# Preparing the weights of a gated cross-attention block: from the opening to between the chunks of attention

**Trace summary.** The page is one execution under the profiler, slowest core; times in us unless marked ns, Lnnn a source line. Parts: engine busy times, 40 slices in busy tenths (PEclk is TensorE's granted clock), DMA queues, the critical chain, the costliest instruction groups (busy, mean ns, idle before and its releaser), DMA issues.

```text
span 1640.2 us, 35700 instructions
## 1 busy us (share of the span) xinstructions
PE 1541.1 (94%) x14916; PEld 1147.6 (70%) x14916; DVE 1210.7 (74%) x2664; ACT 991.5 (60%) x1409; POOL 974.6 (59%) x490
## 2 busy tenths in 40 slices
PE   6799999989999999998899999998989999999878
PEld 4377777764667777785567777777556777778645
DVE  5788888845788888863688888884478888887255
ACT  5677777763157777774317777776414777777321
POOL 0588888850048888882007888885102888889300
PEclk9799999999999999999999999999999999999979
DMA  9112222211012221221002122221100122221000
GB/s 322 54 55 67 62 67 68 65 24 43 1 42 59 71 59 55 66 55 54 1 1 66 55 66 65 66 68 33 43 1 23 55 74 64 70 55 21 4 1 12
DMA packets 85185, 87.44 MB, mean 53 GB/s; under 512 B 58656, under 2 KB 76288, under 8 KB 85024
## 3 DMA queue, kind: packets, MB, share of 16 engines
q1 hardware_dynamic: 79456, 79.65, 17.0%
q10 hardware_dynamic: 5568, 5.51, 1.2%
HBM read 70.46 MB, written 1.84 MB: 44 GB/s over the span
## 4 chain that ended last, share of the span: by engine, by line
PE 82%; DVE 11%; ACT 4%; issue 3%; DMA 0%; POOL 0%; POOLq 0%; DVEq 0%; SPq 0%
PE o_ps L1054 26%; PE sc_ps L1032 24%; PE sc_ps L955 15%; PE a_ps L1006 7%; PE a_ps L955 5%; DVE sc_ps L788 2%; ACT p_f L528 2%; DVE xn L731 2%; DVE o_f L770 1%; PE o_ps L1006 1%; PE a_ps L1010 1%; DVE q_all L720 1%; PE sc_ps L970 1%; PE o_ps L1178 1%; DMA q_all<-in_wqT 0%
## 5 line engine op out<-in xcount | busy, mean ns | idle before, releaser
L426 POOL TENSOR_TENSOR p_hl<-p_f,p_hl 125x896 f16<-125x896 f32 x384 | 720.5, 1891 | 467.5 <-ACT p_f L528 464.2
L1054 PEld LDWEIGHTS o_ps<-keys,p_hl 125*128 125x128 f16 x9216 | 547.0, 97 | 88.5 <-POOL p_hl L426 21.1
L1054 PE MATMUL o_ps<-keys,p_hl 125*128 125x129 f16 (+4 forms) x9216 | 577.3, 213 | 11.6 <-ACT o_f L540 7.6
L1032 PE MATMUL sc_ps<-q_all,keys 128*125 128x448 f16 x2304 | 543.9, 357 | 13.9 <-ACT p_f L528 13.9
L788 DVE SCALAR_TENSOR_TENSOR sc_ps<-sc_ps,mask_c,shift_b 125x896 f32<-125x896 f32 x384 | 444.3, 1157 | 96.3 <-PE sc_ps L1032 84.4
L523 ACT ACTIVATE p_hl<-sc_ps 125x896 f16<-125x896 f32 x384 | 352.2, 917 | 258.0 <-DVE sc_ps L788 258.0
L731 DVE CUSTOM_DVE_ANT_0 xn<-a_ps,mask_b 128x500 f32<-128x500 f32 x609 | 395.5, 674 | 73.3 <-PE a_ps L1006 50.1
L1032 PEld LDWEIGHTS sc_ps<-q_all,keys 128*125 128x125 f16 x2304 | 296.5, 137 | 123.9 <-ACT p_f L528 25.5
L528 ACT ACTIVATE p_f<-sc_ps 125x896 f32<-125x896 f32 x384 | 350.9, 914 | 0.0
L1006 PE MATMUL a_ps<-keys,q_all 128*128 128x500 f16 x609 | 231.3, 381 | 6.9 <-DVE maxes L731 2.5
L632 ACT ACTIVATE p_f<-sc_ps 128x448 f32<-128x448 f32 x56 | 30.4, 543 | 211.6 <-PE sc_ps L955 211.6
(11 more groups left out here) (141 smaller groups left out, 1285.0 us busy)
## 6 DMA issues: line engine op xcount, KB each, us to landing
ct_f<-in_ctxT SPq DMA_DIRECT2D x32, 750.0 KB, 4.2
c_f<-in_ctx SPq DMA_DIRECT2D x32, 750.0 KB
mask_u<-in_maskT SPq DMA_DIRECT2D x32, 187.5 KB
q_all<-in_wqT SPq DMA_DIRECT2D x2, 1024.0 KB, 9.4
keys<-in_wo SPq DMA_DIRECT2D x2, 1024.0 KB, 10.7
p_f<-in_x ACTq DMA_DIRECT2D x4, 448.0 KB, 3.7
xg<-in_x ACTq DMA_DIRECT2D x4, 448.0 KB, 3.9
out<-xg ACTq DMA_DIRECT2D x4, 448.0 KB, 3.2
```

Of the source, the lines that this page charges most:

```text
L426: nc.gpsimd.tensor_tensor(p_hl[0:SP, k % NPB, 1, :], p_f[0:SP, k % 2, :], p_hl[0:SP, k % NPB, 0, :], ALU.subtract).then_inc(p_ready, 1)
L1032: mm = nc.tensor.matmul(sc_ps[k % 2][0:SP, a, 0:HALF], ct[u][kp][:, keys_k], q_all[:, b % GB, qp, a * HALF:(a + 1) * HALF], start=n_pass = ...
L1054: mm = nc.tensor.matmul(o_ps[:, bank, at:at + c1 - c0], p[:, q], cv[u][0:SP, k, c + c0:c + c1], start=k == 0 and t in (0, 3) and n == 0, s ...
```

**Old kernel.**

- median of 3 runs: 1643.05 us (1641.69 to 1644.5)
- profiled execution: 1641.89 us, span 1640.2 us
- PE busy: 1541.1 us (94%)
- DVE busy: 1210.7 us (74%)
- ACT busy: 991.5 us (60%)
- POOL busy: 974.6 us (59%)
- chain that ended last: PE 82%, DVE 11%, ACT 4%, issue 3%
- granted TensorE clock, mean: 0.977

**Computes.**

```python
# x: 32 x 56 x 256, ctx: 32 x 1500 x 128, 16 heads of 128, 8 key heads, all float32
h = layernorm(x)
q = (h @ Wq);  k = ctx @ Wk;  v = ctx @ Wv          # key heads repeated twice
attn = softmax(where(mask, q @ k.T / sqrt(128), -inf))
x = x + tanh(g_xattn) * ((attn @ v) @ Wo)
X = layernorm(x)                                     # 8 experts of 176, top 2, and a shared part of 352
s = sigmoid(X @ gate_w.T);  w = s of the top 2 of (s + bias), divided by their sum
y = sum_e w_e * (silu(X @ W1_e) * (X @ W3_e)) @ W2_e + (silu(X @ sw1.T) * (X @ sw3.T)) @ sw2.T
out = x + tanh(g_ffn) * y
```

**Change tried.** The opening makes M alone; the first transposition of x stands behind its sixth head, and the first keys are split between its last ones. The maximum turns of batch 0 stand between the queries, three at a time, as soon as the queries that they read are there. N is made in eight turns of two heads each, in chunks 4, 7, 8 and 10 of batches 0 and 1. w1, w3 and w2 are cut into 12 parts; each takes two slots, of chunks 7 to 11 of batches 2 to 6: ACT scales the part in the first and makes its high part in the second, POOL makes the low part in the second. (Before, the low part of w1 was DVE's.) TensorE waits for them at the router of the first group. The raw w3 and w2 pass through a buffer of their own, and the transfers are issued behind the loads of batches 0, 5, 6 and 7. Core of the diff:

```diff
+PART_SLOTS = [(i, k) for i in range(2, GB - 1) for k in range(7, NC)]
+MIX_SLOTS = [(i, k) for i in range(2) for k in (4, 7, 8, 10)]
+X_AFTER = 5
+FIRST_AFTER = [4, 6, 8, 11, 13, 15, 15]
...
         room3 = w2_both[:].rearrange("p u t n -> p (u t n)").bitcast(F32)
-        room4 = p_hl[:].rearrange("p u v q -> p (u v q)").bitcast(F32)
...
         w1_f = room3[:, 0:KD * HID].rearrange("p (k n) -> p k n", k=KD)
-        w3_f = room4[:, 0:KD * HID].rearrange("p (k n) -> p k n", k=KD)
...
-        w2_f = [keys[:, 1, :].bitcast(F32)[:, 0:NHA * D].rearrange("p (t n) -> p t n", t=NHA),
-                o_f[:].rearrange("p j d -> p (j d)")[:, 0:(NH - NHA) * D].rearrange("p (t n) -> p t n", t=NH - NHA)]
-        w2_parts = [(w2_f[0], slice(0, NHA)), (w2_f[1], slice(NHA, NH))]
+        w3_f = [stage[:, 0:HID], room3[:, NH * D // 2:NH * D // 2 + HID]]
+        w2_f = stage[:, :].rearrange("p (t n) -> p t n", t=NH // 2)
...
+        halves_of = (slice(0, PART), slice(PART, HID))
+        parts = [(w1_f[:, k, at], [w[:, k, at] for w in w1_hl], 1) for k in range(KD) for at in halves_of]
+        parts += [(w3_f[k][:, at], [w[:, k, at] for w in w3_hl], 2 + k) for k in range(KD) for at in halves_of]
+        parts += [(w2_f[:, t0:t1, :], [w[:, a * (NH // 2) + t0:a * (NH // 2) + t1, :] for w in w2_hl], 4 + 2 * a)
+                  for a in range(2) for t0, t1 in ((0, 4), (4, 7))]
+        N_PARTS = len(parts)
+        PARTS_OF_W1, PARTS_OF_STAGE, PARTS_OF_W2A = 4, 6, 10
...
+        def plan_of(g, i):
+            plan = turn_plan(i < GB - 1, i > 0)
+            for m, (at, k) in enumerate(MIX_SLOTS):
+                if g == 0 and at == i:
+                    plan[k][3].append(("mix", m))
+            return plan
...
+            sp.dma_start(gates_in[:, 0:1], g_xattn.partition_broadcast(128)).then_inc(gates_here, 16)
+            sp.dma_start(gates_in[:, 1:2], g_ffn.partition_broadcast(128)).then_inc(gates_here, 16)
             sp.dma_start(wk_f, wkT.rearrange("h e n -> e h n")).then_inc(wk_in, 16)
             for part in range(2):
                 heads = slice(part * (H // 2), (part + 1) * (H // 2))
                 sp.dma_start(wq_f[:, heads, :], wqT[heads].rearrange("h e n -> e h n")).then_inc(wq_in[part], 16)
-            sp.dma_start(wv_f, wvT.rearrange("h e n -> e h n")).then_inc(wv_in, 16)
-            for part in range(2):
-                heads = slice(part * (H // 2), (part + 1) * (H // 2))
-                sp.dma_start(wo_f[:, heads, :], wo[heads].rearrange("h e n -> e h n")).then_inc(wo_in[part], 16)
...
+            def weights():
+                sp.dma_start(low_rows[:, :], low).then_inc(consts_in, 16)
+                sp.dma_start(pick_sb[:, :, :], pick).then_inc(consts_in, 16)
+                sp.dma_start(wv_f, wvT.rearrange("h e n -> e h n")).then_inc(wv_in, 16)
+                for part in range(2):
+                    heads = slice(part * (H // 2), (part + 1) * (H // 2))
+                    sp.dma_start(wo_f[:, heads, :], wo[heads].rearrange("h e n -> e h n")).then_inc(wo_in[part], 16)
+                sp.dma_start(w1_f, w1.rearrange("(k p) n -> p k n", k=KD)).then_inc(raw_in, 16)
...
+                sp.dma_start(bias_sb[:, :], rbias.partition_broadcast(128)).then_inc(late_consts_in, 16)
+                sp.wait_ge(raw_in, 16)
+                sp.dma_start(w3_f[0], w3[0:128, :]).then_inc(raw_in, 16)
...
+            def weights_w3():
+                sp.wait_ge(raw_in, 32)
+                sp.wait_ge(w_ready, PARTS_OF_W1)
+                sp.dma_start(w3_f[1], w3[128:256, :]).then_inc(raw_in, 16)
...
+            def weights_w2(a):
+                t0, rows = a * (NH // 2), 7 if a == 0 else 6
+                sp.wait_ge(raw_in, 48 if a == 0 else 64)
+                sp.wait_ge(w_ready, PARTS_OF_STAGE if a == 0 else PARTS_OF_W2A)
...
+                sp.dma_start(w2_f[:, 0:rows, :], w2[t0 * 128:(t0 + rows) * 128, :].rearrange("(t p) n -> p t n", p=128)
+                             ).then_inc(raw_in, 16)
+            between = {0: weights, 5: weights_w3, 6: lambda: weights_w2(0), 7: lambda: weights_w2(1)}
...
             nc.gpsimd.memset(cv[0][:, :, DV:VC], 1.0).then_inc(zeroed, 1)
-            pool.wait_ge(w3_hi, 1)
-            nc.gpsimd.tensor_tensor(w3_hl[1][:, :, 0:HID], w3_f, w3_hl[0][:, :, 0:HID], ALU.subtract
-                                    ).then_inc(w3_ready, 1)
...
+                n, step = divmod(PART_SLOTS.index((i, k)), 2)
+                if step == 1 and n < N_PARTS:
+                    raw, (hi, lo), _ = parts[n]
+                    pool.wait_ge(w_hi_ready, n + 1)
+                    nc.gpsimd.tensor_tensor(lo, raw, hi, ALU.subtract).then_inc(w_ready, 1)
...
+                    if g == 0 and (i, k) in PART_SLOTS:
+                        weights(i, k)
...
-            for n, (w_f, tiles) in enumerate(w2_parts):
-                pool.wait_ge(w2_hi, n + 1)
-                nc.gpsimd.tensor_tensor(w2_hl[1][:, tiles, :], w_f, w2_hl[0][:, tiles, :], ALU.subtract
-                                        ).then_inc(w2_ready, 1)
...
+                    raw, (hi, lo), loads = parts[n]
+                    if step == 0:
+                        act.wait_ge(raw_in, loads * 16)
+                        if n == 0:
+                            act.wait_ge(a_used, turns_before(0, 2))
+                        nc.scalar.activation(raw, raw, ACT.Copy, scale=WS).then_inc(w_scaled, 1)
+                    else:
+                        act.wait_ge(w_scaled, n + 1)
+                        nc.scalar.activation(hi, raw, ACT.Copy).then_inc(w_hi_ready, 1)
...
+                            turn[0] += 1
+                            if kind == "mix":
+                                bank = a_banks[(turn[0] - turns_before(g, i) - 1) % 2]
+                                act.wait_ge(a_full, turn[0])
+                                nc.scalar.activation(mix_pair(j)[0], bank, ACT.Copy, scale=NS).then_inc(n_hi_ready, 1)
...
+                    fill(k)
                     next_keys(k, 2)
+                    if g == 0 and (i, k) in PART_SLOTS:
+                        weights(i, k)
...
+            act.wait_ge(gates_here, 32)
...
+            def first_key(n):
+                if n % 2 == 0:
+                    split_ct(0, 0, True, n // 2)
+                else:
+                    masks(0, 0, n // 2)
+            for h in range(H):
+                act.wait_ge(mix_made, h + 1)
+                nc.scalar.activation(m_hl[0][:, :, h, :], m_ps(h), ACT.Copy, scale=WS / DH ** 0.5).then_inc(mix_hi, 1)
+                if h == X_AFTER:
+                    split_x(0, False)
+                if h >= H - 4:
+                    first_key(h - (H - 4))
+            for n in range(4, 2 * NSEG):
+                first_key(n)
+            queries(0)
+            split_c(0, 0, True)
             early_keys(1)
             exponentials(0, 0, True)
...
+                elif kind == "mix":
+                    hi, lo = mix_pair(j)
+                    dve.wait_ge(n_hi_ready, j + 1)
+                    nc.vector.scalar_tensor_tensor(lo, bank, NS, hi, ALU.mult, ALU.subtract).then_inc(a_used, 1)
...
+                    if (g, i, k) == (0, 6, 2):
+                        dve.wait_ge(w_ready, PARTS_OF_W2A)
+                        nc.vector.memset(w2_f[HLAST:128, 6, :], 0.0).then_inc(tail_zeroed, 1)
...
+                                               ALU.mult, ALU.subtract).then_inc(mix_used, 1)
+                if h == X_AFTER:
+                    split_x(0)
             dve.wait_ge(th_ready, 1)
...
+            turn = 0
+            for h in range(H):
+                queries(0, range(h, h + 1))
+                for t in range(NQ):
+                    for s in range(NSEG if FIRST_AFTER[t] == h else 0):
+                        turn += 1
+                        take("seg", s * NQ + t, 0, -1, 1, 0, turn, a_banks)
...
+            for kind, j in FIRST[N_SEG:]:
+                turn += 1
+                take(kind, j, 0, -1, 1, 0, turn, a_banks)
             add_shift(0, 0, 0, N_M)
...
+                    elif g == 0:
+                        pe.wait_ge(mix_used, H - 3 + h)
...
+                elif kind == "mix":
+                    if j == 0:
+                        pe.wait_ge(wv_in, 16)
+                    if j % 4 == 0:
+                        pe.wait_ge(wo_in[j // 4], 16)
+                    for h in (2 * j, 2 * j + 1):
+                        mm = nc.tensor.matmul(bank[:, h % 2 * D:(h % 2 + 1) * D], wv_f[:, h // 2, :], wo_f[:, h, :],
+                                              start=True, stop=True)
...
+                if g == 0:
+                    pe.wait_ge(late_consts_in, 64)
+                    pe.wait_ge(w_ready, N_PARTS)
+                    pe.wait_ge(zeroed, N_ZERO)
...
+            pe.wait_ge(wk_in, 16)
+            for h in range(H):
+                if h % (H // 2) == 0:
+                    pe.wait_ge(wq_in[h // (H // 2)], 16)
+                if h >= 4:
```

(151 more changed lines are left out.)

83 lines of the change are left out of this document (13 added, 70 removed).

**Outcome.** The kernel needs nearly the same time, 0.44% more.

The changed kernel takes 1650.34 us (median of 6 runs, 1648.78 to 1651.51) against 1642.72 us for the kernel before in the same comparison. The ratio is 1.0044, with a 95% interval of 1.0031 to 1.0057: 7.6 us slower. The prediction was 1633 us.

A forecast was written before the change was run, and what follows sets the result against it. It took the opening as a chain of small stages and attention as bound by TensorE (33.26 of 34 us busy). 21 - 7.1 - 4 = 10 us faster, about 1633 us, 1624 to 1640 in 8 of 10 cases.

The forecast's parts named there:

- 21 us won in the opening: Opening: first shift of attention near 55 us instead of 76.4, 21 us less.
- 7.1 us of TensorE: Attention: products of Wv and Wo moved there cost 7.1 us in full, since TensorE has no room.
- 4 us of stalls: Attention: POOL's backlog, ACT's extra delay and the turns for N together put at 4 us.
- ACT's delay: Attention: ACT's two passes a piece fit its 8.5 us; its extra delay is within the 4 us in all.
- the mixed turns: Attention: stalls from the turns for N, within the 4 us in all, besides 7.1 us of TensorE.
- three parts of 1.7 us: Attention's later chunks: up to three POOL pieces a batch, 1.7 us each, against 4.4 us to spare.
- the strongest way to the other side: Five batches lose 15 us to POOL, queries 5 us to half clock, plus 7.1 us: about 1649 us; slower 0.07.
- 1 us a group: Opening: fifteen maximum turns among the queries, in five groups waiting for DVE at 0.68 us a turn, about 5 us.
- the terms of the forecast: Opening: products end near 22 us, queries 18.3, maximum turns about 5 and 4, steps to the shift 4.9.
- a half clock during the queries: Opening: TensorE at half clock during part of the queries, 5 us, in the case for about 1649 us.

The follow-up runs named there:

- the sixth: Changed kernel without ACT's 24 and POOL's 12 passes on w1, w3 and w2, those weights set to zero by POOL: 1646.77 us.

**Why the prediction was wrong.**

It forecast 10 us faster (1633 us); the change is 7.6 us slower (1650.3 against 1642.7). The sum was 21 us won in the opening, less 7.1 us of TensorE for the products of Wv and Wo, less 4 us of stalls. The three kinds of term came out as follows.

**The main cause: the moved work cost 20.5 us inside attention, where 11.1 were forecast, and that is more than the opening gave.** Between the two profiles, batches 0 and 1 are 11.6 us longer and batches 2 to 6 are 8.9 us longer. Left out one at a time: with the eight turns for N taken out of the changed kernel it took 1638.1 us (12.2 less, and batches 0 and 1 were as before to 0.3 us); with POOL's twelve subtractions for the low parts of w1, w3 and w2 taken out it took 1641.1 us (9.2 less, and batches 2 to 6 as before to 0.2 us). Either one alone makes the changed kernel faster than the one before (1643.5 in that comparison).

**The step that failed most: stalls of 4 us "in all" for POOL's backlog, ACT's delay and the mixed turns.** They are 13 us.

- POOL's parts: 8.9 us, 0.74 a part. The forecast set three parts of 1.7 us against 4.4 us of idle time in a batch and so took them as nearly free. A part measured 1.88 us, so three are 5.6. (It was scaled down from one subtraction of 3520 elements; the page of the kernel before has one of 896 elements at 1.89 us, nearer in size to a part's 880.) What weighs more, the idle time does not lie where the parts lie. In the chunks with the key splits POOL's queue is already full; in one batch it ran from 228.7 to 258.8 us without a gap. Over batches 3 to 6 ACT waited up to 1.3 us for its buffer, and TensorE up to 1.4 us with a matmul and 1.5 with a weight load for the low part. The forecast named this place, and the strongest way to the other side named this mechanism (3 us a batch; it is 1.8), but neither counted the queue chunk by chunk.
- ACT's passes, which I had put among the stalls: nothing. With all 24 of them kept and only POOL's left out, batches 2 to 6 were as short as without any part.
- The turns for N: 1.45 us each, 11.6 us. The forecast had TensorE's 0.88 (7.1 in all) "paid in full" and some stall. With the two float32 products of a turn replaced by a matmul of a quarter of the time, the kernel took 1650.4 us, unchanged. With ACT's copy of N's high part left out and the products kept, batches 0 and 1 became 4.1 us shorter (1644.4 us); with both, another 5.4 us shorter (1641.1 us). So there are two limits. One is TensorE's own work, 7.5 us, which the forecast had right at 7.1. The other, 4.1 us above it, is a chain through ACT and DVE. DVE takes work in order and waited 1.71 us a turn (13.7 us, 8 times) for the high part of N; ACT makes that only after the chunk's two exponentials; the next chunk's shift stands behind it on DVE, and the next exponentials behind the shift. In batches 0 and 1 together TensorE was idle for 4.3 us in the changed kernel, 8.7 with the short product and 1.5 without the copy (1.6 in the kernel before): without the copy it is the bound again.

**The opening was mis-sized: 15.8 us won, not 21.** The products of Wq and Wk began at 11.27 us, as forecast at 11. The error is in the maximum turns set between the queries: three of them were priced at 1 us a group. From one query's copy to the next it took 1.14 us without turns and 3.40 with three (26.98 to 30.38), so a group costs 2.3 us and five cost 11.3, not 5. That is nearly the whole miss: the terms of the forecast add up to 54.2 us, and the first shift came at 60.59. DVE makes the low part of the newest query first and then reads the turns; the third turn waits for the first one's bank, and TensorE takes up the next query only after that. TensorE stood idle for 3 of every 10 us there.

**A term that was missing: the end of the first group, +3.5 us in the profiled pair.** The work there is the same. The granted clock (the share of TensorE's full clock that it was given) is not: in two stretches of 10 us it averaged 0.66 and 0.66 in the changed kernel, 1.00 and 0.83 in the one before. The clock falls to half (1.2 of 2.4 GHz) after TensorE's pauses at the end of attention and at the router. The kernel before has both falls after its second and third groups too and escaped one after the first; from the end of batch 7 to that of batch 8 five of the six experiments took 153.2 to 155.6 us (the sixth was lengthened by its own zero fills), against 151.85 in the kernel before and 155.30 in the changed one. With ACT's copy left out, the same two stretches had 0.83 and 0.83 and this stretch was 1.9 us shorter, with its own work unchanged. That the 3.5 us are the change's doing was not shown. Without it the account still reads -15.8 + 11.6 + 8.9 = 4.7 us slower, so it does not decide the sign.

Of the 20.5 us, then, 7.5 are TensorE's own work (7.1 forecast) moved into a stage that it bounds, 4.1 are the wait for ACT's copy, and 8.9 are POOL's queue.

The forecast's way to the other side came out at 1649 us, close to the 1650.3 measured, but partly by luck. It had 15 us for POOL's backlog (8.9 measured) and 5 us for a half clock during the queries, where the granted clock was 1.00 from 21 to 51 us; it had neither the longer opening nor the chain through ACT's copy nor the end of the first group.

**What to carry to other kernels.**

Before moving work from an opening into the main stage, lay each piece into the chunk where it will stand: an engine with 4 us idle in a batch had none in the half of it where the pieces went. A result that passes from one in-order engine to another and back inside a chunk closes a chain through both, and the chain can cost more than the arithmetic. Two ways out, neither tried here, are to let the engine that is waited for do it ahead of its long work, or to let one engine do both halves. And when making a product shorter changes nothing, look for a second limit just above it before calling the product free: here its 5.4 us showed in full once the copy was gone.

**What the runs showed of the hardware.**

The same pause of TensorE, in the same code, is followed by half clock in one run and not in another. Stretches of 10 us at the end of attention and at the router in the changed kernel, with the busy time of PE, PEld, DVE, ACT and POOL, then the granted clock, the DMA share and GB/s:

```profile
361.00:371.00 10.00, 7.73 (x29) 3.68 (x30) 4.79 (x17) 5.46 (x12) 0.00 (x0) 0.66 0.17 46
416.00:426.00 10.00, 7.71 (x31) 4.73 (x32) 6.02 (x14) 0.32 (x1) 0.00 (x0) 0.66 0.00 0
```

and in the kernel before:

```profile
356.00:366.00 10.00, 7.39 (x41) 4.09 (x42) 5.13 (x18) 5.47 (x13) 0.00 (x0) 1.00 0.15 46
409.00:419.00 10.00, 7.85 (x41) 5.20 (x42) 6.78 (x15) 0.54 (x1) 0.00 (x0) 0.83 0.00 0
```

In the first stretch the kernel before ran 41 matmuls in the 10 us in which the changed kernel ran 29, with TensorE busy for 7.4 and 7.7 us. Ahead of these matmuls TensorE had paused for 1.00, 1.82 and 1.55 us in both traces; behind the last pause they start 0.19 us apart in the kernel before (from 359.56 us) and 0.37 in the changed one (from 364.23 to 369.4). The Trainium skill (page "TensorE: Matmul & The Clock Gate", part 1) says that the gate watches activity on a count of its own that does not start anew with the kernel. By that rule, moving a stage by a few microseconds can win or lose such a fall; the traces agree in that the outcome changes with unchanged work, but no run here moved the stage alone.

A subtraction by POOL of 128x880 elements (float32 less float16, to float16) took 1.88 us, 2.1 ns for each of the 880. The long one of the old opening, with 3520, took 6.86 us, 1.95 ns each, so its work cut in four cost a tenth more. Others in the trace before took 5.17 us for 2816 (1.84 ns each) and 1.64 us for 768 (2.13). The Trainium skill (page "GPSIMD Engine Reference", section "Elementwise — side-by-side cycle accounting") gives about 2.6 cycles an element for an operation with two inputs, and 4497 ns for an addition of 2048 float32 elements, 2.2 ns each; the short subtractions here agree with that, and the long ones are a tenth or more below it.
